# Attention and channel-mix layer: earlier places for the maxima's transfers and a split end stage

**Trace summary.** How to read it: one execution, slowest core, us unless ns; L and a number is a source line. 1 busy time by engine, 2 the same in 40 slices (tenths; PEclk the granted TensorE clock), 3 DMA queues, 4 the chain that set the end, 5 groups by cost and what they waited for, 6 DMA issues and landing times.

```text
span 66.4 us, 1803 instructions; the slowest of 8 cores (65.7 to 66.4 us)
## 1 busy us (share of the span) xinstructions
PE 58.0 (87%) x680; PEld 42.9 (65%) x680; DVE 45.9 (69%) x112; ACT 36.3 (55%) x80; POOL 30.2 (45%) x63
## 2 busy tenths in 40 slices
PE   0899928999999979989899999999989999978930
PEld 0899917899965165555466666666668957956820
DVE  3390499229996998598685787877955848947760
ACT  0160544476464044673586897967779767637400
POOL 5388675128989950202020184838687255030000
PEclk9999999999999999999999999999999999999999
DMA  0766652404799993554040051400000000000022
GB/s 0 161 135 121 116 152 41 142 6 116 172 124 221 209 123 63 135 143 120 15 128 31 10 164 15 144 6 0 11 0 1 10 0 0 0 0 0 0 80 78
DMA packets 5194, 4.96 MB, mean 75 GB/s; under 512 B 978, under 2 KB 4210, under 8 KB 5186
## 3 DMA queue, kind: packets, MB, share of 16 engines
q1 hardware_dynamic: 4578, 3.81, 25.8%
q0 software_dynamic: 320, 0.85, 6.3%
q10 hardware_dynamic: 288, 0.20, 2.5%
HBM read 2.18 MB, written 0.26 MB: 37 GB/s over the span
## 4 chain that ended last, share of the span: by engine, by line
PE 58%; issue 9%; SPq 8%; DVE 8%; ACT 5%; POOL 4%; DMA 3%; POOLq 1%; DVEq 0%
PE ps_mx L859 11%; PE ps_st L953 9%; SPq L257 7%; PE ps_pv L973 7%; PE ps_mx L932 6%; DVE neg_max L664 4%; PE ps_mx L884 3%; ACT probs L578 3%; PE ps_st L884 3%; DMA q_stack<-mT 3%; PE ps_bg L884 2%; PE ps_st L893 2%; PE ps_mx L920 2%; PE ps_bg L995 2%; PE ps_st L1048 2%
## 5 line engine op out<-in xcount | busy, mean ns | idle before, releaser
L664 DVE TENSOR_REDUCE neg_max<-ps_mx 128x1 f32<-128x512 f32 x32 | 20.6, 685 | 5.7 <-PE ps_mx L932 5.6
L578 ACT ACTIVATE probs<-ps_st 128x1024 f32<-128x1024 f32 x16 | 16.2, 1021 | 3.2 <-PE ps_st L953 2.7
L859 PE MATMUL ps_mx<-ident_b 128*128 128x128 bf16 x92 | 7.8, 264 | 3.1 <-POOL ident_b L330 1.9
L953 PE MATMUL ps_st<-q_stack,k_stack 98*128 98x128 bf16 x128 | 9.6, 219 | 0.3 <-DMA q_stack<-mT 0.3
L932 PE MATMUL ps_mx<-k_stack,q_stack 96*128 96x512 bf16 (+1 forms) x30 | 9.4, 382 | 0.2
L859 PEld LDWEIGHTS ps_mx<-ident_b 128*128 128x128 bf16 x92 | 7.4, 123 | 3.3 <-POOL ident_b L330 1.9
L953 PEld LDWEIGHTS ps_st<-q_stack,k_stack 98*128 98x128 bf16 x128 | 7.9, 99 | 2.2 <-issue 1.6
L368 POOL CAST m_part<-neg_max 128x4 bf16<-128x4 f32 x7 | 1.3, 187 | 14.5 <-DVE neg_max L664 14.5
L973 PE MATMUL ps_pv<-probs,v_aug 128*32 128x128 f32 x192 | 7.5, 278 | 0.1
L973 PEld LDWEIGHTS ps_pv<-probs,v_aug 128*32 128x32 f32 x192 | 4.6, 109 | 2.6 <-issue 2.0
L336 POOL DMA_INDIRECT h_all<-e,id_c x4 | 4.1, 1024 | 1.9 <-DVE id_c L621 1.1
(11 more groups left out here) (156 smaller groups left out, 107.9 us busy)
## 6 DMA issues: line engine op xcount, KB each, us to landing
wT<-w SPq DMA_DIRECT2D x6, 256.0 KB, 3.1
k_stack<-k_part SPq DMA_DIRECT2D x9, 128.0 KB, 3.4
q_stack<-q_part SPq DMA_DIRECT2D x10, 64.0 KB, 2.4
k_stack<-k_part POOLq DMA_DIRECT2D x2, 128.0 KB, 3.7
k_stack<-k_part ACTq DMA_DIRECT2D x1, 128.0 KB, 5.6
q_stack<-mT SPq DMA_DIRECT2D x8, 2.0 KB
out<-y SPq DMA_DIRECT2D x1, 128.0 KB, 1.7
out<-y SPq DMA_DIRECT2D x2, 64.0 KB, 1.6
```

Source lines behind the costliest of these rows:

```text
L578: nc.scalar.activation(probs[:, first:first + PAIR].rearrange("p h t q -> p (h t q)"), ps_st[s % 2][:].rearrange("p h t q -> p (h t q)"), ...
L664: nc.vector.tensor_reduce(neg_max[:, n:n + 1], ps_mx[n % 2][:], AX.X, ALU.max, negate=True).then_inc(mx_reduced, 1)
L859: mm(bank[:, 0:P], ident_b[:], ident_b[:], start=True, stop=True)
L953: last = mm(ps_st[s % 2][:, i, kt, :], k_stack[0:KS + NM, g * GH + h, own(kt)], q_stack[0:KS + NM, g * GH + h, own(t)], start=True, stop=True)
```

**Starting point.**

| | before |
|---|---|
| time, median of 3 runs | 68.42 us (68.08 to 70.86) |
| time of the profiled execution | 68.23 us |
| its span, slowest core (all cores) | 66.4 us (65.7 to 66.4) |
| granted TensorE clock | 1.0 on seven cores, 0.996 on one |
| busy: TensorE, VectorE, ScalarE, GpSimd | 58.0, 45.9, 36.3, 30.2 us |

**Computes.**

```python
def reference(x, e, Wq, Wk, Wv, W_r, W_k, W_v, mu_r, mu_k):   # x: 4 x 512 token ids, e: 8000 x 256
    h = one_hot(x) @ e                       # ids outside the vocabulary give rows of zeros
    a = layernorm(h)
    q, k, v = (a @ W.T split in 16 heads of 16, for W in (Wq, Wk, Wv))
    h = h + softmax(q @ k.T / sqrt(256)) @ v     # per head, over all 512 positions
    n = layernorm(h)
    prev = n shifted by one position, zeros first
    xr, xk = mu_r * n + (1 - mu_r) * prev, mu_k * n + (1 - mu_k) * prev
    r = sigmoid(xr @ W_r.T)
    k_act = square(relu(xk @ W_k.T))
    return h + r * (k_act @ W_v.T)
```

**Modification.** It changes where work is placed, and fuses one pair of instructions:

- The transpose of the second group's maxima moves ahead of the first scores; ScalarE copies it before the first exponential, and the sync queue sends it ahead of the last four copies into the stacks. ScalarE copies the first group's maxima before it issues its own two copies, no longer after.
- One copy of the query's second part goes to GpSimd's queue; GpSimd's first subtraction comes later; ScalarE copies the last `xnT` tile ahead of the query's first part.
- The weighted sums of the sixth group are done half in step 12 and half in step 13.
- At the end, the last transpose of sums comes ahead of both key products of tile 0; receptance's second half of tile 0 follows the transposes of tile 1; one receptance mix of tile 0 moves between the statistics and the scaling of tile 1; tanh moves behind the first copies of tile 1; centring and scaling of the second norm become one instruction.

```diff
-MT_AT.update({0: (-1, GH + 2), 1: (0, MIDDLE)})
+MT_AT.update({0: (-1, GH + 2), 1: (-1, AHEAD + 1)})
...
-           + 2 * [range(NT), range(0)])
+           + [range(0, 2), range(2, NT), range(NT), range(0)])
...
-        fv_pieces = ((0, slice(0, C), ps_mx[1][:, 0:C]),
-                     (1, slice(0, C // 2), st_bank[3][:, 0:C // 2]), (1, slice(C // 2, C), ps_pv[:, 0:C // 2]))
+        fv_pieces = ((0, slice(0, C), st_bank[3][:, 0:C]),
+                     (1, slice(0, C // 2), ps_mx[1][:, 0:C // 2]), (1, slice(C // 2, C), ps_pv[:, 0:C // 2]))
...
-            sp.wait_ge(part1_ready, Q0 + 1)
-            fill(nc.sync, 0, False, 1, 2, filled_max[0])
...
             fill(nc.sync, 1, True, 0, 5, filled[1])
+            sp.wait_ge(taken["mT"], 2)
+            fill_maxima(nc.sync, 1)
             fill(nc.sync, 1, False, 1, 3, filled[1])
             fill(nc.sync, 1, False, 0, 4, filled[1])
             sp.wait_ge(part2_late, 2)
             fill(nc.sync, 1, False, 2, 5, filled[1])
             fill(nc.sync, 1, True, 2, 4, filled[1])
-            sp.wait_ge(taken["mT"], 2)
-            fill_maxima(nc.sync, 1)
...
-            without_first_part(Q0, 1)
+            pool.wait_ge(part1_ready, Q0 + 1)
+            fill(nc.gpsimd, 0, False, 1, 2, filled_max_other[0])
             pool.wait_ge(part0_ready, K0B + 1)
             fill(nc.gpsimd, 0, True, 0, 2, filled_max_other[0])
+            without_first_part(Q0, 1)
...
+            xT_out(3)
             first_part(Q0)
-            xT_out(3)
...
+            shared("mT", 0)
             fill(nc.scalar, 1, False, 0, 1, filled_max_other[1])
             fill(nc.scalar, 1, True, 0, 2, filled_max_other[1])
-            shared("mT", 0)
             shared("halo_s", 0)
             v_out(0)
             v_out(1)
+            shared("mT", 1)
...
+            for c in range(NC):
+                as_previous(1, 1, c)
             tanh_of(0)
-            for m in (1, 0):
-                for c in range(NC):
-                    as_previous(m, 1, c)
+            for c in range(NC):
+                as_previous(0, 1, c)
...
-                dve.wait_ge(ln2_aggr, t + 1)
-                nc.vector.tensor_scalar(yc[:, t, :], h2[:, t, :], mean_var2[:, t, 0:1], None, ALU.subtract
-                                        ).then_inc(ln2_centred, 1)
...
-                dve.wait_ge(ln2_centred, t + 1)
-                nc.vector.tensor_scalar(yn[:, t, :], yc[:, t, :], rstd2[:, t:t + 1], None, ALU.mult
-                                        ).then_inc(ln2_done, 1)
+                nc.vector.tensor_scalar(yn[:, t, :], h2[:, t, :], mean_var2[:, t, 0:1], rstd2[:, t:t + 1],
+                                        ALU.subtract, ALU.mult).then_inc(ln2_done, 1)
...
-            for m in (1, 0):
-                for c in range(NC):
-                    mix(m, 0, c)
+            for c in range(NC):
+                mix(1, 0, c)
+            mix(0, 0, 0)
             statistics(1, 0)
...
             norm2_centre(1)
+            mix(0, 0, 1)
             norm2_scale(1)
...
+                if (t, i) == (1, 1):
+                    pe.wait_ge(tanh_done, 1)
...
+            for kind, i in SHARED_AT[-1, AHEAD + 1]:
+                shared(kind, i)
             for s in range(STEPS):
...
-            key_mixing(0, 0)
             for kind, i in SHARED_AT[STEPS + STEPS_OF, MIDDLE]:
                 shared(kind, i)
-            key_mixing(0, 1)
-            receptance(0)
-            value_mixing(0, range(0, 1))
-            keep_warm(4, st_bank[3])
+            for i in range(NC):
+                key_mixing(0, i)
+            receptance(0, range(0, 1))
+            value_mixing(0)
             transpose_norm2(1)
-            value_mixing(0, range(1, NC))
-            keep_warm(2, st_bank[3])
+            receptance(0, range(1, NC))
+            keep_warm(2, ps_mx[1])
```

More of the change, by code:

```diff
@@ L99 @@
 SUMS_AT = ([range(0)] * 3 + [range(NT)] + [range(2 * (s % 2), 2 * (s % 2) + 2) for s in range(4, LEAD + 1)]
-           + 2 * [range(NT), range(0)])
-PLACES = ([(-1, n) for n in range(AHEAD + 1)]
+           + [range(0, 2), range(2, NT), range(NT), range(0)])
+PLACES = ([(-1, n) for n in range(AHEAD + 2)]
           + [(s, place) for s in range(STEPS + STEPS_OF + 1) for place in (MIDDLE, END)])
@@ L153, in build @@
         rstd2 = sb("rstd2", [P, NQ])
-        yc, yn, halo_yT = sb("yc", [P, NQ, C]), sb("yn", [P, NQ, C]), sb("halo_yT", [P, NC])
+        yn, halo_yT = sb("yn", [P, NQ, C]), sb("halo_yT", [P, NC])
         mu_prev, prevT = sb("mu_prev", [P, 2, NC]), sb("prevT", [P, 2, NC, TQ + 1])
@@ L220, in build @@
         eps2_placed = sem("eps2_placed")
-        ln2_stats, ln2_aggr, ln2_rstd, ln2_centred, ln2_done = (
-            sem(f"ln2_{n}") for n in ("stats", "aggr", "rstd", "centred", "done"))
+        ln2_stats, ln2_aggr, ln2_rstd, ln2_done = (sem(f"ln2_{n}") for n in ("stats", "aggr", "rstd", "done"))
         yT_full, prev_ready = sem("yT_full"), sems("prev_ready", 2)
@@ L925, in scores_for_max @@
                     if n == max(GH * FIRST[c], MASKED):
-                        pe.wait_ge(filled_max[c], 16 * 2 * (MAX_SLOTS - 1))
-                        pe.wait_ge(filled_max_other[c], 16 * 2)
+                        pe.wait_ge(filled_max[c], 16 * (3 if c == 0 else 4))
+                        pe.wait_ge(filled_max_other[c], 16 * (3 if c == 0 else 2))
                 few = n < AHEAD or n // GH == FIRST[1]
@@ L1042, in key_mixing, with receptance @@
                 last.then_inc(fk_full, 1)
-            def receptance(t):
+            def receptance(t, channels=range(NC)):
                 pe.wait_ge(w_loaded[WR], 16)
-                pe.wait_ge(r_mixed, NC * (t + 1))
-                for c in range(NC):
+                for c in channels:
+                    pe.wait_ge(r_mixed, NC * t + (c + 1 if t == 0 else NC))
                     last = mm(fr_bank[t], xrT[:, c, own(t)], wT[:, WR, c, :], start=(c == 0), stop=(c == NC - 1))
-                last.then_inc(fr_full, 1)
+                if channels[-1] == NC - 1:
+                    last.then_inc(fr_full, 1)
             def value_mixing(n, channels=range(NC)):
```

**Estimate beforehand.** TensorE was taken to bound the kernel from the second group's scores on. Front +0.7, middle -0.1 and end -0.1 summed to +0.5, from 68.42 to 68.9 us, range 68.0 to 69.4.

**Outcome.** Change in run time: +1.6%.

| | before | changed |
|---|---|---|
| time, median | 68.66 us (68.08 to 70.86, 4 runs) | 70.66 us (69.29 to 72.14, 4 runs) |
| ratio to before | 1 | 1.016, 95% interval 1.008 to 1.023 |
| time of the profiled execution | 68.23 us | 69.29 us |
| its span, slowest core (all cores) | 66.4 us (65.7 to 66.4) | 67.5 us (66.8 to 67.5) |

The kernel became slower, by 1.6%. In some executions one or more cores ran a stretch at TensorE's lower clock; this ratio leaves those out and the medians don't, so the two medians lie further apart than the ratio says.

A forecast was written before the change was run, and what follows sets the result against it.

The forecast's parts named there:

- The early transpose costs 1.0, less the 0.28 of the transfer's wait, so +0.7: Front: second group's maxima transpose waits for GpSimd's split, first scores 1.0 us later; 0.28 wait for maxima's transfer goes; +0.7.
- The wait of 0.28: Front, second group's scores: 0.28 us wait for the maxima's transfer, issued behind seven copies, was to go away.
- The prediction's way to a faster kernel: Front: earlier transfers bring first two groups' maxima sooner, transpose costs TensorE only 0.22; gains 0.28, 0.3, 0.3; 67.8 us.
- the sum at the front: Front, up to the second group's scores: 1.0 later less 0.28 of transfer wait, +0.7 us.
- TensorE carries the front's delay to the end without slack: From second group's scores on: TensorE runs 31.88 to 46.24 us with hardly a gap; moving 31.88 moves the end.
- The halved sums give 0 to 0.1 back: Middle, sixth group's sums: step 14's scores start earlier, ScalarE's 0.34 wait can close; counted 0 to -0.1 us.
- The end gives 0 to 0.2 back: End: last transpose no longer behind a key product, some 0.1 of it left by VectorE; 0 to -0.2 us.

**Why the prediction missed.**

The kernel takes 1.6% longer (interval 0.8 to 2.3%). The loss arises ahead of the first exponential, and its cause is two moves there of like cost: the transpose of the second group's maxima ahead of the first scores, with its transfer (0.73 us), and a copy moved onto GpSimd's queue, which delays GpSimd and through it VectorE (0.65 us). With everything ahead of the first step put back the kernel is level with the one before (ratio 1.002, 0.996 to 1.008). The microseconds here are distances in the profiles, medians over the cores at full clock, from the start of the first masked product of maxima: the last result stands at 45.70 before, 47.22 changed, 45.73 with the front put back.

- **"The early transpose costs 1.0, less the 0.28 of the transfer's wait, so +0.7": right.** With that transpose and its transfer put back, the last result came 0.73 us earlier. The single pieces hold too: the transpose waited for GpSimd's split (0.70 in the changed trace), and putting it back alone brought the first scores 1.08 earlier (10.39 to 9.31). The wait of 0.28 was for a transfer issued behind eight copies, not the seven that the prediction counts. The prediction's way to a faster kernel, the first two groups' maxima coming sooner, didn't happen: the first group's were transposed at 6.13, not 5.35.
- **The step that failed is the sum at the front: it left out GpSimd.** The prediction counted the move of one copy to GpSimd's queue and its later subtraction as nothing, as it isn't in the text at all. It costs 0.65 us: with it put back alone the last result comes at 46.57 in place of 47.22. The time then was 1.011 of before (1.001 to 1.021) in place of 1.016 (1.008 to 1.023); these intervals overlap, so the distance is what shows it. Issuing the copy took the 0.6 us gap in which GpSimd had made a subtraction, so its later subtractions run later. VectorE's split of the first group's maxima ends within 0.02 us of one of these (23.98 and 23.97 changed, 23.57 and 23.55 before), and TensorE's transpose of them moved from 5.35 to 6.13 us after the first masked product. The rows were in the trace of before: a subtraction of four columns on VectorE that took 0.57 us, and ended with GpSimd's. The Trainium skill, "SBUF — State Buffer", section "Who interferes with whom", states it as a rule: a VectorE instruction with two SBUF inputs excludes a GpSimd instruction that reads SBUF, a cast in one of VectorE's two-port modes excludes GpSimd's too, and the one that is issued second waits for the whole of the first. The traces here agree, down to four columns: 0.16 to 0.18 us when free, 0.57 to 0.74 in the cases shown here where they were held.
- **"TensorE carries the front's delay to the end without slack": right.** The changed kernel is 1.48 us late at the second group's scores (14.98, 13.50) and 1.53 at the transpose of the last group's maxima (31.62, 30.09).
- **"The halved sums give 0 to 0.1 back": wrong, they cost 0.24.** The exponential of step 14 writes the buffer that these sums read, so it now waits 0.57 for them, where it had waited 0.34 for scores; and the halves take TensorE 0.64 us each, the whole 1.08. With the sums whole again, the stretch from the transpose of the last group's maxima to the last result is 15.36 us, with them halved 15.60.
- **"The end gives 0 to 0.2 back": too small.** With the sums whole but the end stage new, that stretch is 15.36 us, and in the kernel before it is 45.70 - 30.09 = 15.61: the end gives 0.25. It cancels the middle's cost. Which of the end's changes gives it wasn't run.
- **The sum.** Predicted +0.7 - 0.1 - 0.1 = +0.5. Shown: +0.73 + 0.65 + 0.24 - 0.25 = +1.37 of the 1.52 between 45.70 and 47.22. About 0.15 is left: with GpSimd put back the first group's transpose still stood 0.17 behind before (5.52, 5.35). ScalarE's new order and when the first copies land are what is left for it; they weren't run alone. By the ratio the kernel lost only about 1.1 us (1.6% of 68.42), less than the 1.52 of the distances, which leave out all that comes ahead of the first masked product. That product started 17.9 us into the span before and 17.6 changed (medians of one execution each), which is part of the difference; whether the change did that stays open.

The direction held. The 68.9 (68.0 to 69.4) did not: the median is 70.66, and of the four executions only the fastest, 69.29, lies in the range. The two slowest of them, 71.36 and 72.14, had cores at a lower mean clock (0.975 and 0.948), which a sum of waits at the full clock doesn't hold.

**What to carry to other kernels.**

Price an instruction that is moved onto GpSimd's queue by what it pushes back, also through VectorE: look in the trace for tiny VectorE instructions that take far longer than their kind and end with one of GpSimd's. In an engine that works in order, a task that is moved ahead of ready work costs the wait for its own input, even where the task is short. And a transfer put ahead of others in a queue makes those wait for its source; look up when each of them is needed before it trades places.

**What the runs showed of the hardware.**

- **GpSimd holds a VectorE instruction of four columns.** VectorE's cast of four columns took 0.17 us when free, and 0.74 while a subtraction of 128x512 ran on GpSimd. Which of the two instructions of VectorE's split is held differed from core to core, and their common end hardly did: with GpSimd's queue put back, the first group's transpose followed 5.49 us after the first masked product where the subtraction was held, and 5.48 where the cast was.
- **One wait of TensorE of a microsecond or more can cost far more than itself.** With the second group's transpose put back but its transfer left early, three cores waited 1.42 to 1.55 us for a copy in the fourth step. The granted clock of each fell to 0.50, that is to 1.2 GHz, during the wait or less than a microsecond behind it, stayed there for some microseconds of dense work, and their spans were 69.2 to 70.9 us. Four cores that waited 0.62 to 1.13 us at the same place kept the full clock and took 66.9 to 67.2 us. The length of the wait doesn't decide it alone: with GpSimd's queue put back as well, one core waited 1.39 us there at the full clock, and on another that waited 0.87 it fell. Nor is this wait the only occasion: in the kernel with the sums whole, where it was 0.38 us at most in the profile, 11 of 40 core spans had a mean clock under 0.99, against 3 of 32 of the changed kernel. The Trainium skill, "TensorE: Matmul & The Clock Gate", section "Part 1: The HAM clock gate", says that the gate knows a full and a half rate and goes by how busy the array has lately been; the rows agree in the two levels (1.00 and 0.50), and the falls of these three cores come with TensorE's idle time or right behind it.

These are the waits ahead of that product, for cores 3, 6, 7 (clock fell) and 5 (clock stayed) of the kernel with the transpose alone put back:

```profile
37.00 0.59 PE L929 MATMUL ps_mx<-k_stack,q_stack 96*128 96x512 bf16 x2 [1.55 <-DMA k_stack<-k_part]
```

```profile
35.25 0.59 PE L929 MATMUL ps_mx<-k_stack,q_stack 96*128 96x512 bf16 x2 [1.42 <-DMA k_stack<-k_part]
```

```profile
35.45 1.01 PE L929 MATMUL ps_mx<-k_stack,q_stack 96*128 96x512 bf16 x2 [1.46 <-DMA k_stack<-k_part]
```

```profile
34.80 0.59 PE L929 MATMUL ps_mx<-k_stack,q_stack 96*128 96x512 bf16 x2 [1.13 <-DMA k_stack<-k_part]
```
